# A fourth split block per tile, phi's rest moved from VectorE to GpSimd and a transfer, and a new step table, in an attention and whitening kernel

## The diff under test

- Block 4 of each tile becomes a split block: ScalarE rounds it (as it does block 5), VectorE subtracts the rest. The product with g is then three fp32r matmuls in place of one float32 matmul.
- `phi_lo` goes from VectorE to GpSimd, which writes into a new buffer `phi_rest` in rows 0 to 31; SyncE moves it into rows 64 to 95 of `phi` by a transfer (`phi_rest_rows`), three steps after the step of `STACK_STEPS`. PE waits for these transfers (`s_prest`) in place of `s_philo`.
- The tables of steps are new. On SyncE, the load of x^T is issued 2 steps behind `XHI_STEPS` in place of 3, and the store of y and the load of x at step 6 of a tile in place of 5, behind `turn_max`. GpSimd's transfer that sums y goes from step 7 to 6, and VectorE's split of g from 4 and 11 steps behind the turn to 2 and 10.
- `dump`, which nobody reads, has one buffer in place of two, in the opening too.
- In the whitening, the turn of tile 1 stands ahead of the product of tile 0 and waits for the summary's last use of its bank (`f_bias`).

```diff
     CHUNK_STEPS = range(0, STEPS, STEPS // CHUNKS)
-    PROJ_STEPS = (1, 5, 11, 17, 21, 25, 33, 39)
-    MOMENT_STEPS = (15, 31, 47, 59)
+    PROJ_STEPS = (1, 5, 11, 17, 21, 25, 33, 37)
+    MOMENT_STEPS = (15, 29, 43, 59)
     TURN_STEP = 51
-    XHI_STEPS = (1, 11, 16, 19, 24, 31, 33, 44)
-    STACK_STEPS = (10, 15, 19, 21, 24, 30, 36, 42)
-    SPLIT = (0, 2, 5)
-    REST_ON_VECTOR = ()
-    HALF_ON_SCALAR = (5,)
+    XHI_STEPS = (3, 11, 16, 19, 28, 32, 34, 42)
+    STACK_STEPS = (10, 13, 19, 21, 27, 28, 36, 40)
+    SPLIT = (0, 2, 4, 5)
+    REST_ON_VECTOR = (4,)
+    HALF_ON_SCALAR = (4, 5)
...
         phi_pool = sb("phi_pool", [DA, 2, P])
+        phi_rest = sb("phi_rest", [DA, 2, P], F32R)
...
+                    def phi_rest_rows(k):
+                        buf, place = which(k)
+                        cols = slice(place * P, (place + 1) * P)
+                        sp.wait_ge(s_philo, k + 1)
+                        sp.dma_start(phi[2 * DA:3 * DA, buf, cols].bitcast(F32),
+                                     phi_rest[:, k % 2, :].bitcast(F32)).then_inc(s_prest[k % 2], 16)
+
...
                             turn_max(t + 2)
-                        k = projected(q, XHI_STEPS, 3)
+                        k = projected(q, XHI_STEPS, 2)
...
                             second_phi(k)
-                        if b == 5 and t >= 1:
+                        k = projected(q, STACK_STEPS, 3)
+                        if k is not None:
+                            phi_rest_rows(k)
+                        if b == 6 and t >= 1:
...
                             pe.wait_ge(s_copied[image % 2], 32 * TILES * ((image + 1) // 2))
-                            pe.wait_ge(s_philo, done)
+                            pe.wait_ge(s_prest[0], 8 * done)
+                            pe.wait_ge(s_prest[1], 8 * done)
...
                         act.wait_ge(s_max, k + 1)
-                        if k >= 2:
-                            act.wait_ge(s_z, k - 1)
-                        act.activation(dump[:, k % 2, :], half_of("chunk", k), ACT.Exp,
+                        if k >= 1:
+                            act.wait_ge(s_z, k)
+                        act.activation(dump[:, :], half_of("chunk", k), ACT.Exp,
...
                                           theta[0:DA, buf, cols].bitcast(F32), ALU.subtract).then_inc(s_th_lo, 1)
-
-                    def phi_lo(k):
-                        buf, place = which(k)
-                        dve.wait_ge(s_phihi, k + 1)
-                        cols = slice(place * P, (place + 1) * P)
-                        dve.tensor_tensor(phi[2 * DA:3 * DA, buf, cols], phi_pool[:, k % 2, :],
-                                          phi[0:DA, buf, cols].bitcast(F32), ALU.subtract).then_inc(s_philo, 1)
...
                             theta_lo(k)
-                        k = projected(q, STACK_STEPS, 1)
-                        if k is not None:
-                            phi_lo(k)
-                        k = due(q - 4, "turn_g")
+                        k = due(q - 2, "turn_g")
...
                             split_g(k)
-                        k = due(q - 11, "turn_g")
+                        k = due(q - 10, "turn_g")
...
+                    def phi_lo(k):
+                        buf, place = which(k)
+                        pool.wait_ge(s_phihi, k + 1)
+                        if k >= 2:
+                            pool.wait_ge(s_prest[k % 2], 16 * (k // 2))
+                        cols = slice(place * P, (place + 1) * P)
+                        pool.tensor_tensor(phi_rest[:, k % 2, :], phi_pool[:, k % 2, :],
+                                           phi[0:DA, buf, cols].bitcast(F32), ALU.subtract).then_inc(s_philo, 1)
+
...
                                 split_e(q + ahead)
-                        if b == 7 and t >= 1:
+                        if b == 6 and t >= 1:
...
                             split_y(t - 2)
+                        k = projected(q, STACK_STEPS, 1)
+                        if k is not None:
+                            phi_lo(k)
...
         OUTS = len(out_sb)
-        white_sems = (w_turn, w_hi, w_lo, sem("w_mm"), sem("w_outa"), sem("w_outv"), [sem(f"w_st{k}") for k in range(OUTS)])
+        white_sems = (w_turn, w_hi, w_lo, sem("w_mm"), sem("w_outa"), sem("w_outv"), [sem(f"w_st{k}") for k in range(OUTS)], f_bias)
...
                     if k == 1:
+                        pe.wait_ge(s_free, 1)
+                        turn(n, 1)
                         product(n, 0, first)
-                        turn(n, 1)
```

More of the change, by code:

```diff
@@ L119, in attention_whitening_kernel @@
         recip = sb("recip", [P, 2, NC])
-        dump = sb("dump", [P, 2, M], mybir.dt.bfloat16)
+        dump = sb("dump", [P, M], mybir.dt.bfloat16)
         e_val = sb("e_val", [P, RING, NT])
@@ L151, in attention_whitening_kernel @@
         s_sum = sem("s_sum")
+        s_prest = [sem("s_prest0"), sem("s_prest1")]
         s_copied = [sem("s_copied0"), sem("s_copied1")]
@@ L343, in exp_sum @@
                     act.wait_ge(o_max, k + 1)
-                    if k >= 2:
-                        act.wait_ge(o_z, k - 1)
-                    act.activation(dump[:, k % 2, :], areas[k], ACT.Exp,
+                    if k >= 1:
+                        act.wait_ge(o_z, k)
+                    act.activation(dump[:, :], areas[k], ACT.Exp,
                                    bias=neg_max[:, t % TURNS, j:j + 1].bitcast(F32),
@@ L638, in _ @@
                         sp.wait_ge(s_copied[k], 32 * TILES * len(range(2 - k, GROUP, 2)))
+                        sp.wait_ge(s_prest[k], 8 * TILES * (GROUP - 1))
                     white.sync(sp)
@@ L1673, in whitening @@
     first_ready = turn == 0
-    s_turn, s_hi, s_lo, s_mm, s_outa, s_outv, s_st = sems
+    s_turn, s_hi, s_lo, s_mm, s_outa, s_outv, s_st, s_free = sems
     turned = [ps_scores[:, k, :].rearrange("p (a n) -> p a n", a=2) for k in range(2)]
```

## The program it belongs to

```python
theta = einsum('bhwc,cd->bhwd', x, w_theta)             # 32 channels, 4096 places an image
phi   = maxpool2x2(einsum('bhwc,cd->bhwd', x, w_phi))   # 32 channels, 1024 places
attn  = softmax(einsum('bnd,bmd->bnm', theta, phi))
g     = maxpool2x2(einsum('bhwc,cd->bhwd', x, w_g))     # 128 channels, 1024 places
x     = sigma * (attn @ g) @ w_out + x
...
m   = mean(x_flat, axis=1); f = x_flat - m              # 256 x 65536
ff  = (1 - EPS) * (f @ f.T / (n - 1)) + EPS * eye(256)
out = solve_triangular(cholesky(ff), eye(256)) @ f * gamma + beta
```

## Baseline

| | us |
|---|---|
| median of 3 runs | 2542.37 (2540.82 to 2543.91) |
| the profiled execution, its own time | 2546.3 |
| its span, first to last instruction | 2544.4 |
| PE busy in the span | 2476.2 |
| VectorE, ScalarE, GpSimd busy | 1884.8, 1780.8, 1464.3 |
| mean granted clock of TensorE | 0.990 of full speed |

### One profiled run, no edit

One profiled execution on the slowest core, in us unless ns is written; L12 is line 12 of the kernel. 1 busy time (PEld: TensorE's weight loads), 2 busy tenths in 40 slices (PEclk: granted clock), 3 DMA queues, 4 the chain that ended last, 5 costly groups with the idle time before them and its releaser, 6 DMA issues.

```text
span 2544.4 us, 36029 instructions
## 1 busy us (share of the span) xinstructions
PE 2476.2 (97%) x10828; PEld 1807.8 (71%) x10828; DVE 1884.8 (74%) x2458; ACT 1780.8 (70%) x3077; POOL 1464.3 (58%) x1160
## 2 busy tenths in 40 slices
PE   8999999999999999999999999999999999999998
PEld 4676767676767676776767676767676677888886
DVE  6877787878777787878787878787878655666665
ACT  5777777777777777777777777777777761555554
POOL 3566666666767676666676767666666662111111
PEclk9999999999999999999999999999999999999999
DMA  4445545455555464645464645555545445999994
GB/s 139 123 121 146 129 131 137 123 141 135 137 131 145 120 153 113 155 115 148 122 154 119 157 119 144 127 130 132 144 118 133 112 114 198 347 356 354 357 356 186
DMA packets 198232, 414.71 MB, mean 163 GB/s; under 512 B 91696, under 2 KB 95920, under 8 KB 198064
## 3 DMA queue, kind: packets, MB, share of 16 engines
q1 hardware_dynamic: 160800, 278.94, 36.2%
q0 software_dynamic: 36720, 133.71, 21.2%
q10 hardware_dynamic: 544, 0.07, 0.0%
HBM read 201.72 MB, written 134.22 MB: 132 GB/s over the span
## 4 chain that ended last, share of the span: by engine, by line
PE 90%; DVE 4%; issue 3%; DMA 1%; ACT 1%; SPq 0%; DVEq 0%; ACTq 0%; POOL 0%; POOLq 0%
PE ps_oy L776 20%; PE ps_scores L704 9%; PE ps_st L743 9%; PE ps_scores L495 5%; PE ps_scores L1711 4%; PE ps_scores L496 4%; PE ps_oy L766 3%; PE ps_oy L767 3%; PE ps_oy L772 3%; PE ps_oy L791 2%; PE ps_oy L792 2%; PE ps_oy L793 2%; PE ps_scores L683 2%; PE ps_scores L682 2%; PE ps_scores L673 2%
## 5 line engine op out<-in xcount | busy, mean ns | idle before, releaser
L879 ACT ACTIVATE dump<-ps_scores,neg_max 128x1024 bf16<-128x1024 f32 x503 | 560.3, 1114 | 293.9 <-DVE neg_max L1010 291.9
L887 ACT ACTIVATE e_val<-ps_st 128x512 f32<-128x512 f32 x1024 | 592.6, 596 | 224.0 <-PE ps_st L743 219.8
L1161 POOL TENSOR_TENSOR e_lo<-e_val,e_hi 128x512 fp32r<-128x512 f32 x384 | 521.4, 1358 | 354.1 <-ACT e_hi L896 333.6
L1010 DVE TENSOR_REDUCE neg_max<-ps_scores 128x1 fp32r<-128x1024 f32 x503 | 613.1, 1221 | 114.6 <-PE ps_scores L704 111.2
L776 PE MATMUL ps_oy<-e_val,g_val 128*128 128x512 f32 x1280 | 660.4, 597 | 0.0
L743 PE MATMUL ps_st<-theta,phi 97*128 97x512 f32 x1024 | 487.9, 477 | 4.3 <-ACT e_val L887 2.2
L704 PE MATMUL ps_scores<-phi,theta 96*128 96x512 f32 x1006 | 411.6, 491 | 38.4 <-ACT dump L879 36.6
L1173 POOL TENSOR_TENSOR y_split<-y_val,y_split 128x1024 fp32r<-128x1024 f32 x127 | 323.2, 2545 | 196.5 <-DVE y_split L1068 196.5
L704 PEld LDWEIGHTS ps_scores<-phi,theta 96*128 96x128 f32 x1006 | 188.3, 192 | 200.0 <-issue 129.4
L1143 POOL TENSOR_TENSOR x_lo<-x_raw,x_hi 128x1024 fp32r<-128x1024 f32 x118 | 288.3, 2444 | 14.3 <-ACT x_hi L848 14.3
L1060 DVE SCALAR_TENSOR_TENSOR y_val<-ps_oy,recip,x_nat 128x256 f32<-128x256 f32 x512 | 223.5, 478 | 76.5 <-PE ps_oy L793 74.0
(11 more groups left out here) (232 smaller groups left out, 4714.2 us busy)
## 6 DMA issues: line engine op xcount, KB each, us to landing
x_nat<-in_xN SPq DMA_DIRECT2D x128, 512.0 KB, 5.4
y_spill<-y_val SPq DMA_DIRECT2D x127, 512.0 KB, 3.0
y_sum<-y_val POOLq DMA_DIRECT2D x127, 512.0 KB, 6.0
x_raw<-in_xT SPq DMA_DIRECT2D x120, 512.0 KB, 3.9
theta<-y_spill SPq DMA_DIRECT2D x64, 512.0 KB, 6.3
y_split<-y_spill SPq DMA_DIRECT2D x64, 512.0 KB, 6.4
out<-y_val POOLq DMA_DIRECT2D x64, 512.0 KB, 6.0
out<-x_nat POOLq DMA_DIRECT2D x64, 512.0 KB, 6.0
```

Source lines behind the costliest of these rows:

```text
L879: act.activation(dump[:, k % 2, :], half_of("chunk", k), ACT.Exp, bias=neg_max[:, t % TURNS, j:j + 1].bitcast(F32), accum_out=total[:, t % ...
L887: act.activation(e_val[:, q % RING, :], ps_st[:, q % 2, :], ACT.Exp).then_inc(s_e, 1)
L1010: dve.tensor_reduce(neg_max[:, t % TURNS, j:j + 1], half_of("chunk", k), AX.X, ALU.max, negate=True).then_inc(s_max, 1)
L1161: pool.tensor_tensor(e_lo[:, splits(q) % SPLIT_RING, :], e_val[:, q % RING, :], e_hi[:, splits(q) % SPLIT_RING, :].bitcast(F32), ALU.subtr ...
```

## On the chip

The kernel now needs 2.1% less time.

| | before | after |
|---|---|---|
| median of the runs, us | 2541.77 (2540.82 to 2543.91) | 2487.48 (2486.17 to 2490.53) |
| span of the profiled execution | 2544.4 | 2489.0 |
| mean granted clock | 0.990 | 0.995 |

The changed kernel takes 0.9785 of the time before (95% interval 0.9772 to 0.9798). The page's busy line, against the earlier trace rows: PE goes from 97% to 98%, with less work in it.

The account below looks back on a forecast made before the run. TensorE, busy 97%, bounds the kernel with its own work plus its waits. 18 + 36.6 + 13 + 8 + 2 - 8 - 10 - 8 = 51.6 us off 2546.3 gives 2494.7, in the runs' terms 2490 us; range 2462 to 2535.

Parts of the forecast that it names:

- the cleaner case: Whole kernel: the three losses, 26 us together, don't come, giving 2464 us; chance 0.14.
- Fourth split, 18: PE, block 4: three fp32r products for one f32, 0.15 us less in 15 images of 8 blocks, 18 us gained.
- Phi's rest, 36.6 and 13: VectorE loses 120 subtractions: PE's 15 waits at L704 go, 36.6 us, and the lost clock behind them, 13.
- the prediction's rival of the moved wait: VectorE's theta's rest or block 4's meets x_lo or y_split, a chunk waits 2.4 us again: 2532 us; chance 0.18.
- Moments at 43, 8: Moments moved from step 47 to 43: half of the 17.2 us that L495's weights waited, 8 us gained.
- Theta's rest at step 22, 8, at most 11: VectorE: blocked by GpSimd's e_lo and x_lo, 0.75 us over its mean; 8 us lost, between nothing and 11.
- the rest has slack of several steps and costs nothing: Other moved steps on SyncE, GpSimd, ScalarE and for g's split: early enough for their readers, cost nothing.
- Projection at 37, 10: Projection moved from step 39 to 37: L791 and the chunk behind wait 0.7 us in 15 images, 10 us lost.
- Copy and rest of block 4, 8: ScalarE's rounding and VectorE's subtraction of block 4: mostly covered by gaps, 8 us lost, bounds nothing and 78.
- L757 between 45 and 60 us: Sign in the profile after: score weight loads wait 45 to 60 us in all, over 100 if the copy isn't covered.
- Whitening, 2: PE's gaps ahead of the first and second whitening products are filled or go: 2 us gained, at most 2.1.
- What decides is the place: VectorE: phi's rest stood ahead of a maximum with x_lo under it; block 4's stands right behind one.

Follow-up runs that it names:

- e1: Kernel before with phi's rest alone moved to GpSimd, with its transfer and the single dump: 2536.3 us, ratio 0.9977.
- e10: Kernel before with phi's rest on GpSimd and the moments of step 31 at 29: 2488.9 us, ratio 0.9786.
- e6: Changed kernel with the old step table and its fixed distances: 2465.0 us, ratio 0.9698.
- e11: Kernel before with phi's rest on GpSimd and, on VectorE, theta's rest put ahead of the copy y_split: 2484.7 us, ratio 0.9761.
- e12: Changed kernel with the second entry of STACK_STEPS back at 15 from 13: 2477.1 us, ratio 0.9733.
- e3: Changed kernel without its fourth split block, so three splits as before: 2501.9 us, ratio 0.9847.
- e2: Kernel before with the fourth split block alone: 2552.1 us, ratio 1.0042.
- e7: Changed kernel with phi's rest back on VectorE, without its transfer: 2528.6 us, ratio 0.9938.
- e4: Changed kernel with theta's copies at step 22 instead of 21 in STACK_STEPS: 2475.8 us, ratio 0.9742.
- e13: Changed kernel with the last projection back at step 39 and its stack step at 42: 2490.1 us, ratio 0.9781.

## Review

### Why the prediction came out, and which steps missed

The sum of 51.6 was met by 54.3, but some of its terms missed, in both directions. Theta's rest and a wait that was not named cost 8 us more than forecast, the projection and block 4 some 8 less: that these cancel is luck. (2546.3 - 51.6 - 3.9 is 2490.8, not 2490, and the cleaner case of 2464 lies a little above the 2462 at which the range starts.)

- **Fourth split, 18:** 1.11 us an image less work, 17 in 15 images. Right.
- **Phi's rest, 36.6 and 13:** the waits of steps 22 to 25 in the kernel before, lost clock in them, come to 3.5 us an image over the 0.28 that step 24 keeps without them, 52 in all, and none is left. The size is right, but the step behind it is short: "All 15 waits go" took the instruction away and asked for no more. In e1 they go and return as 38.0 us of another wait: the prediction's rival of the moved wait, in a place that it did not name. The table's moments at 29 are by themselves enough to keep it away from e1 (e10); but e6 has them at 31 and no such wait, so that the change needed this entry is not shown.
- **Moments at 43, 8:** the wait at step 47 was 0.57 us an image, 8.5 in all, and is gone. But it is gone in e1 too, where the moments stand at 47. The gain belongs to phi's rest, the move brought none.
- **Theta's rest at step 22, 8, at most 11:** 0.87 us more an image at step 24, 13, outside my bounds; up to 0.25 of it comes with the split (e3). I put it down to a PE that is 2.4 us earlier; but PE is as early in e6, e10 and e11, and the wait there is 0.28. The cause is STACK_STEPS 13 for 15 (e12), which I had in the sentence "the rest has slack of several steps and costs nothing". I asked whether each moved item is early enough for its reader, and not whom it lets start first on GpSimd.
- **Projection at 37, 10:** 0.28 and 0.23 us, 7.7. Right in kind and place.
- **Copy and rest of block 4, 8:** e3 against the change gives 0.16 us an image, 2 us. Mis-sized; and the sign that I gave for it, L757 between 45 and 60 us, missed with 64.0, which the new table raised (64.2 in e3 without the copy, 50.1 in e6 with the copy and the old table).
- **Whitening, 2:** from the last score matmul (`ps_st`) to PE's last one, the kernel before, e1, e2, e10 and e11, with the old order, take 428.3 to 430.9 us, mean 429.1; the change and the eight others with the new one 424.6 to 429.0, mean 426.8. That is 2.3, but the two ranges overlap. From the end of the summary's last subtraction (x_lo) to PE's last matmul they don't: 380.3 to 381.4 against 376.7 to 379.9, means 2.7 apart, the lost clock in them. The change's own profiled execution gains 1.4 by this, as the 6 us around the start of its whitening ran at 0.50 of the clock (0.90 before).
- **Not named:** 0.21 us at step 50 of each image, 3 us, which the old table has not (e6). Which of its entries makes it is open.

"What decides is the place" of the part against the change was right, and e1 is the proof on the other side. The Trainium skill, Perfetto Trace Analysis, section Optimizing Scalar/DVE Operations, warns that moving work between GpSimd and VectorE might not help; of phi's rest by itself that is what the run shows (0.9977). Where the order on the engines keeps it out of the way, it is the largest gain of the change: without it the changed kernel is 41 us slower (e7).

### What to carry to other kernels

When an instruction that holds others up is moved to another engine, list what it meets there: who runs beside it, who is released by it, and what is queued behind each of them. Parts of a change that share an engine's order are not to be priced apart: the fourth split cost 11 us alone and gained 14 beside the moved phi's rest and the new table (e2, e3), and the new table, of which one entry cures e1, costs 22 us once the split is in (e6). In a table written by hand, try each entry by itself; one number was worth 10 to 12 us in e4 and e12, and 52 came from the exchange of two neighbours in e11.

### What was not expected of the hardware

A VectorE subtraction with both operands in SBUF that starts while a GpSimd instruction runs is held until that one ends, and in some places for those behind it too: 1.29 us behind one phi_rest (e11), 3.0 to 3.4 behind x_lo and e_hi (e13, in 14 images), 5.76 to 5.77 behind three (e1, in all 15 images). It isn't always GpSimd's whole row. For 60 of the 120 theta's rests of the changed kernel VectorE gets its turn after the first instruction, though the next follows without a gap, and then it is GpSimd's next one that is held, as here (e_hi takes 1.07 us, and 0.60 when it meets nothing):

```profile
747.16 2.39 POOL L1147 TENSOR_TENSOR x_lo<-x_raw,x_hi 128x1024 fp32r<-128x1024 f32 x1
748.37 1.72 DVE L1000 TENSOR_TENSOR theta<-tp_val,theta 32x512 fp32r<-32x512 f32 x1
...
749.49 1.07 POOL L1160 CAST e_hi<-e_val 128x512 fp32r<-128x512 f32 x1
```

What decides between one instruction and the whole row, no run here shows. The one that starts first goes first, with starts as little as 0.01 us apart (e11).

The Trainium skill, SBUF — State Buffer, section SBUF: two separate sides, says that of VectorE's instructions those with two SBUF inputs, or in a mode that uses both ports, contend with GpSimd. The traces agree on the first kind: o_lo, which reads `ps_oy` in PSUM and o_hi in SBUF, takes 0.68 to 0.69 us in each of its 127 instructions in the stream of the changed kernel, though 82 of them start while GpSimd's y_split runs, while theta's rest, as wide per lane, ranges from 0.68 to 1.73.
